# Where ScalarE leaves the feed-forward layernorm's inverse deviation: SBUF or PSUM

### What does this kernel compute?

```python
def ffn_layer(x, g, bln, W1, b1, W2, b2):
    mu = x.mean(-1, keepdims=True)
    var = ((x - mu) ** 2).mean(-1, keepdims=True)
    xn = (x - mu) / jnp.sqrt(var + 1e-05) * g + bln
    hg = xn @ W1 + b1
    a, gate = jnp.split(hg, 2, -1)
    return a * jax.nn.gelu(gate, approximate=False) @ W2 + b2
for i in range(DEPTH):
    x = attn_layer(shift_tokens(x), Wqkv[i], q_scale[i], k_scale[i], Wo[i]) + x
    x = ffn_layer(shift_tokens(x), ln_g[i], ln_b[i], W1[i], b1[i], W2[i], b2[i]) + x
```

### Which lines change?

The exponential writes its result over the variance, in the second half of PSUM bank 7, where the logarithm has read it, and no longer to the SBUF tile `f_sd`. VectorE's product reads it from there as its second tensor. The logarithm still goes to `f_sd`. Waits, order and sizes stay.

```diff
@@ def rstd(j) @@
                     nc.scalar.activation(SD[:, :], F_PS[:, FT:2 * FT], ACT.Ln, bias=C.eps[:, 0:1]).then_inc(S["lnd_done"], 1)
                     act.wait_ge(S["lnd_done"], j + 1)
-                    nc.scalar.activation(SD[:, :], SD[:, :], ACT.Exp, scale=-0.5).then_inc(S["rstd_done"], 1)
+                    nc.scalar.activation(F_PS[:, FT:2 * FT], SD[:, :], ACT.Exp, scale=-0.5).then_inc(S["rstd_done"], 1)
@@ def normal_rest(j) @@
                     dve.wait_ge(S["rstd_done"], j + 1)
-                    nc.vector.scalar_tensor_tensor(out=XC[:, :], in0=XC[:, :], scalar=cc[:, 0:1], in1=SD[:, :], op0=ALU.mult,
+                    nc.vector.scalar_tensor_tensor(out=XC[:, :], in0=XC[:, :], scalar=cc[:, 0:1], in1=F_PS[:, FT:2 * FT], op0=ALU.mult,
                                                    op1=ALU.mult).then_inc(S["xg_done"], 1)
```

### What does the profiler show before the change?

The page is one execution under the profiler, slowest core; times in us unless marked ns, Lnnn a source line. Parts: engine busy times, 40 slices in busy tenths (PEclk is TensorE's granted clock), DMA queues, the critical chain, the costliest instruction groups (busy, mean ns, idle before and its releaser), DMA issues. The chain is left out here.

```text
span 2953.0 us, 96471 instructions; the slowest of 8 cores (2918.1 to 2953.0 us)
## 1 busy us (share of the span) xinstructions
PE 2565.5 (87%) x39794; PEld 1844.7 (62%) x39992; DVE 2101.5 (71%) x3899; ACT 1695.4 (57%) x3085; POOL 1414.6 (48%) x1526
## 2 busy tenths in 40 slices
PE   6996999999999997999689999999999689479985
PEld 3543777777777773334367777777777354247763
DVE  4774888888888853888478888888887378535545
ACT  2354777777777762465577777777776434222221
POOL 0005887878787740000397878878775000203310
PEclk8897999999999996898799999999999889677977
DMA  1003233323232221000232323233222200100000
GB/s 56 2 2 97 78 80 84 85 80 87 78 99 69 69 53 50 1 2 2 73 92 72 94 75 89 80 84 84 80 69 66 90 2 2 74 8 1 1 2 8
DMA packets 88780, 163.88 MB, mean 55 GB/s; under 512 B 20180, under 2 KB 23647, under 8 KB 86936
## 3 DMA queue, kind: packets, MB, share of 16 engines
q1 hardware_dynamic: 88344, 157.69, 19.1%
HBM read 56.23 MB, written 0.52 MB: 19 GB/s over the span
## 5 line engine op out<-in xcount | busy, mean ns | idle before, releaser
L712 POOL TENSOR_TENSOR f_t<-f_t 128x512 f32<-128x512 f32 x384 | 499.8, 1302 | 142.5 <-DVE f_t L579 136.2
L1365 ACT ACTIVATE h_e<-banks 128x1024 f32<-128x1024 f32 (+1 forms) x288 | 274.4, 978 | 261.7 <-PE banks L1264 168.0
L726 POOL TENSOR_TENSOR f_qn<-f_t,f_rn 128x512 f32<-128x512 f32 x384 | 401.4, 1045 | 16.1
L1380 DVE TENSOR_REDUCE h_nm<-banks 128x1 f32<-128x512 f32 (+3 forms) x640 | 352.3, 600 | 55.9 <-PE banks L1246 30.9
L442 ACT ACTIVATE f_sq<-banks 128x512 f32<-128x512 f32 x384 | 226.8, 591 | 162.1 <-PE banks L282 161.0
L597 DVE TENSOR_REDUCE f_nm<-banks 128x8 f32<-128x512 f32 x192 | 132.8, 692 | 250.6 <-PE banks L319 249.2
L301 PE MATMUL banks<-c_ident,f_qn 128*128 128x128 f32 x1536 | 251.2, 287 | 37.7 <-ACT f_pt L472 21.4
L576 DVE TENSOR_TENSOR f_t<-banks,f_lt 128x512 f32<-128x512 f32 x384 | 262.0, 682 | 18.8 <-ACT f_sq L442 13.4
L579 DVE TENSOR_TENSOR f_t<-banks,f_lt 128x512 f32<-128x512 f32 x384 | 261.4, 681 | 0.0
L114 POOL MEMSET f_xh<- 128x1 f32 x2 | 0.2, 98 | 534.7 <-POOLq L38 534.7
L588 DVE TENSOR_REDUCE f_ns<-f_sq 128x8 f32<-128x512 f32 x384 | 251.9, 656 | 0.0
(11 more groups left out here) (252 smaller groups left out, 5900.2 us busy)
## 6 DMA issues: line engine op xcount, KB each, us to landing
f_v<-f_vt SPq DMA_DIRECT2D x576, 128.0 KB
f_v<-f_vt SPq DMA_DIRECT2D x384, 64.0 KB
f_wraw<-in_f_wa SPq DMA_DIRECT2D x60, 256.0 KB, 3.1
f_w<-in_f_w SPq DMA_DIRECT2D x12, 533.0 KB, 4.3
f_wo<-in_f_wo SPq DMA_DIRECT2D x12, 512.0 KB, 5.3
h_stack<-in_h_stack SPq DMA_DIRECT2D x3, 1536.0 KB, 9.1
h_qs<-h_np SPq DMA_DIRECT2D x192, 1.0 KB
f_k<-in_f_wa SPq DMA_DIRECT2D x2, 1536.0 KB, 7.3
```

The costliest lines, as they stand in the source:

```text
L712: nc.gpsimd.tensor_tensor(T3[:, n % 3, :], T1[:, n % 2, :], T2[:, n % 2, :], ALU.add).then_inc(S["t3_done"], 1)
L726: nc.gpsimd.tensor_tensor(QN[:, m % 2, :].rearrange("p (h d) -> p h d", d=DH), T3[:, m % 3, :].rearrange("p (h d) -> p h d", d=DH), RN[:, ...
L1365: nc.scalar.activation(E[:, n % EBUF, :, :, c0:FT], ps[:, :, :, c0:FT], ACT.Exp, scale=scale).then_inc(S["exp_done"], 1)
L1380: nc.vector.tensor_reduce(out=NM[:, u % RING, k, qt, 2 * a + j:2 * a + j + 1], in_=ps[:, 0:width(cq, qt, k)], axis=AX, op=ALU.max, negate= ...
```

### What were the times without the change?

| what | value |
|---|---|
| time, median of 3 runs | 2959.79 us (2958.35 to 2961.89) |
| the profiled execution's own time | 2954.79 us |
| span of its slowest core (core 6) | 2953.0 us (all cores 2918.1 to 2953.0) |
| mean granted TensorE clock of that core | 0.914 |
| busy: PE, DVE, ACT, POOL | 87%, 71%, 57%, 48% |
| the product L635: executions, busy, idle just before | 48, 27.6 us, 20.6 us behind ACT L491 |
| the exponential L491: executions, busy | 48, 20.0 us |
| low input halves L562: executions, busy, mean | 48, 66.7 us, 1389 ns |

### Faster or slower?

New time over old: 0.9959, so close to no change.

The changed kernel took 2947.51 us in the median of 18 runs, the kernel before 2960.44 us in the same sessions. The ratio is 0.9959, with a 95% interval of 0.9941 to 0.9976: about 12 us less (2960 x 0.0041), between 7 and 17. Where a row of before is needed at the same place, it is also of core 0 (2939.2 us, clock 0.919).

A forecast was written before the change was run, and what follows sets the result against it. No engine is full in the feed-forward stacks; VectorE sets the slot's pace. Earlier additions, 8 to 9 us, and products no longer held, 1 to 2 us, sum to about 10 us, so 2950 us, range 2940 to 2960.

The forecast's parts named there:

- TensorE's share: In the feed-forward stacks: the low input halves L562 and L563 also free TensorE's next projection; no size of its own given.
- The product reads PSUM, and the addition no longer stops for it: Feed-forward stacks: with the deviation in PSUM, product L635 leaves GpSimd's addition L712 alone, which ends 0.21 to 0.23 us earlier.
- L562 is tied to the addition's end: Low input half L562 stands still for GpSimd's addition (median 1487 ns, shortest 418), so it and what follows come earlier.
- About 44 slots of this kind: About 44 of 48 slots show a stretched L562; 44 x 0.22 is 9.7 us, 8 to 9 taken, some meeting other waits.
- Held products lose their hold: The few L635 products that are themselves held, up to 1265 ns against 486, lose that hold, worth 1 to 2 us.
- A faster exponential earns little: A faster exponential or product by itself earns little, because L562 is tied to the end of GpSimd's addition.
- The way to end slower: L562 gets in ahead of GpSimd's addition, holding it 0.42 us instead of 0.22; 44 slots, about 2968 us; chance slower 0.05.

### Why was the prediction right?

The main cause is a stall between VectorE and GpSimd, and not a faster instruction. While the layernorm's product (L635) read two tensors from SBUF, GpSimd's addition (L712), which started 0.12 us behind it, lasted 1.49 to 1.50 us instead of 1.28, and VectorE's next instruction, the low input half L562, stood still until that addition was nearly over. With the product's second tensor read from PSUM alone, and ScalarE left as it was, the addition took 1.28 us, and the 22 products of a stack that run at a steady pace went from 723.17 to 717.60 us; the complete change gave 717.62. The prediction had this mechanism and the sum right. It had TensorE's share in it wrong, and the size of one term.

- *The product reads PSUM, and the addition no longer stops for it, 0.21 to 0.23 us in each slot.* Right. In 34 of the 48 slots with a product (the common slots) it starts just ahead of the addition, and the distance from one such product to the next fell from 34.35 to 34.12 us. The Trainium skill, page "SBUF — State Buffer", section "Who interferes with whom", says that a VectorE instruction with two SBUF inputs contends with a GpSimd instruction that reads SBUF. This trace agrees: the addition took 1.49 to 1.50 us beside such a product and 1.28 beside one with a single tensor in SBUF.
- *L562 is tied to the addition's end, so it and what follows come sooner; these halves also free TensorE's next projection.* Right for VectorE. L562 fell from 1487 to 1291 ns in the median, and the maxima that follow (L597) start 0.20 us sooner after the product. Not so for TensorE: its next projection (L280) started 2.65 us after the product before, 2.67 after, and 2.65 with only the product's tensor moved. The gain went on through VectorE to ScalarE's exponential of the attention (L436), which waited 1.46 us for VectorE before and 1.23 after.
- *About 44 slots of this kind, 9.7 us, of which 8 to 9 arrive.* Nearly. 44 executions of L562 took over 1 us, but two of them stand in slots without a product, at 1.01 to 1.02 us both before and after, so 42 count. Common slots lie 0.22 us closer together (34.347 and 34.123 in the mean), which makes about 9.4 us over 42, and nothing of it was lost to other waits.
- *Held products lose their hold, 1 to 2 us.* Too small. In 8 slots GpSimd's table (L697) held the product to 0.83 us; these gave 0.44 us each, 0.21 more than the common ones, so 1.7 us. In 2 slots the product took 1.27 us, and the maxima start 0.57 us sooner, 1.1 us. That is 2.8 us in all. The two stacks together gain 11.0 us at the steady pace, and about 12 with the 1.1 behind it; whether that 1.1 arrived isn't shown. The prediction took about 10, and the times say 12, with 7 to 17 as the interval.
- *A faster exponential earns little.* Right. It takes 388 ns and not 416, and with it alone, the product still reading SBUF, the steady stretch of a stack became only 0.64 us shorter. On top of the product's new tensor it adds nothing that can be seen (717.60 us without it, 717.62 with it), since GpSimd's addition sets the end: L562 takes 1268 ns in the median without it, and 1291 with it, as it starts sooner and ends with the addition.
- *The way to end slower, that L562 gets in ahead of the addition and delays it by its whole 0.42 us.* The order changes, in the 8 slots with a late table: L562 starts 0.12 us ahead, the addition takes 1.47 us, so it is delayed by 0.20 and not 0.42, and L563 behind it takes 1.40. Yet those slots became shorter, because the addition was stopped for as long before, by the product (1.46 us). It ends at the same place, and L562, which ran behind it before, is then already done.

The range of 2940 to 2960 us held the time of 2947.51. The total is less sharp than the stacks: behind the last product the same code takes 623.1 to 650.5 us on the cores of one execution of the kernel before, at granted clocks of 0.84 and 0.80. In the one trace of the kernel after, cores 0 to 3 took 647 to 653 us there, so the gain is not to be read from the spans of single traces.

### What carries over to other kernels?

Look for instructions whose duration has two values for one shape. Where VectorE and GpSimd run side by side and each takes two SBUF tensors, the one that comes second is stretched (here an addition to 1.49 us from 1.28, a product to 1.27 us from 0.48), and what lies behind it pays too. Then follow the gain to the instruction that really waits: here it was ScalarE's, and not TensorE's. Moving one operand to PSUM can be worth more than the instruction's own time: here an edit that saves 5 ns in the product's median gained about 0.25 us for each product (12 us over 48). Read the gain from the distance between repeats of the same instruction in one trace, when the total scatters by more than what is sought.

### What did the runs show of the hardware that was not expected?

- A product with one tensor in SBUF and one in PSUM runs undisturbed inside a GpSimd addition (0.48 us, against 1.27 us with both tensors in SBUF), though its per-partition scalar, `f_cc`, is still in SBUF. The scalar doesn't count as a second tensor here.
- Whoever comes first goes through: where L562 started 0.12 us ahead of the addition it took 0.45 us and the addition 1.47; where it started 0.27 us behind, it took 1.29 us and the addition 1.28. The wait is not shown as idle time but as a longer duration of the instruction that stands still.
- The end of a GpSimd instruction holds nothing any more. In the common slot of the kernel before, the product with two SBUF tensors starts 0.17 us before the table L697 ends (925.08 against 924.61 + 0.64), and takes its usual 0.48 us. A held L562 ends 0.28 us behind the addition (925.49 + 1.49 against 925.21 + 1.49), though it takes 0.42 us by itself, so by this estimate it was let in some 0.14 us before the recorded end.
- ScalarE's exponential of 128x256 f32 out of SBUF takes 388 ns into PSUM and 416 into SBUF. The Trainium skill, page "ScalarE: Activation LUTs", section "Step-by-step: what each stage is for", calls PSUM the destination with the lower latency; these rows agree, by 28 ns.
